# A new order of the engine lists in two stages of a sparse-attention block, without filler matmuls in the second

## The diff under test

The work stays the same, item by item, except that attend's three groups of filler matmuls (8, 9 and 3) are gone. In bridge the lists of TensorE, ScalarE and VectorE have a new order, and in attend those too; GpSimd's and SyncE's lists are untouched. In attend TensorE scores the far keys of a tile before it turns the probabilities of the tile before; gathers come earlier in relation to the other items; on ScalarE the copies OT(0) and OT(1) follow and precede other exponentials than before, and the last tile's normalising on VectorE comes ahead of the gate of tile 2.

```diff
@@ bridge, TensorE
             centre()
+            variance()
             rope_queries(1)
-            variance()
@@ bridge, ScalarE
+            shift_x1()
             exp_ln_table()
-            shift_x1()
             magnitude(0)
+            square_centred()
             exponential(0)
-            square_centred()
             logarithm(0)
...
+            gelu(0)
             keep_content(0)
-            gelu(0)
             keep_content(1)
@@ bridge, VectorE
             softplus(0)
-            turn_rope(0)
-            sum_rope(0)
             norm_hidden()
             local_products(0)
-            local_sums(0)
+            turn_rope(0)
+            hidden(0)
+            sum_rope(0)
             softplus(1)
+            hidden(1)
             turn_rope(1)
             sum_rope(1)
-            hidden(0)
+            local_sums(0)
+            hidden(2)
             local_products(1)
+            add_hidden()
             local_sums(1)
-            hidden(1)
-            hidden(2)
-            add_hidden()
@@ attend, TensorE
-            local_scores(0)
             gather(0)
             gather(1)
+            local_scores(0)
             gather(2)
             gather(3)
+            far_scores(0)
+            gather(4)
+            gather(5)
             turn_values(0, 0)
-            gather(4)
             turn_values(0, 1)
-            far_scores(0)
-            gather(5)
             gather(6)
             gather(7)
+            local_scores(1)
+            far_scores(1)
             probs_T(0, 0)
             probs_T(0, 1)
-            local_scores(1)
+            gather(8)
             probs_T(0, 2)
             probs_T(0, 3)
+            gather(9)
             turn_values(1, 0)
             turn_values(1, 1)
-            far_scores(1)
-            gather(8)
+            gather(10)
+            gather(11)
             weigh(0)
-            gather(9)
+            gather(12)
             project_out(0)
+            gather(13)
             turn_back(0)
-            gather(10)
+            local_scores(2)
             probs_T(1, 0)
             probs_T(1, 1)
-            gather(11)
             probs_T(1, 2)
             probs_T(1, 3)
-            local_scores(2)
             turn_values(2, 0)
             turn_values(2, 1)
             far_scores(2)
-            gather(12)
             weigh(1)
-            gather(13)
+            gather(14)
             project_out(1)
+            gather(15)
             turn_back(1)
-            gather(14)
+            local_scores(3)
             probs_T(2, 0)
+            far_scores(3)
             probs_T(2, 1)
-            gather(15)
             probs_T(2, 2)
             probs_T(2, 3)
-            local_scores(3)
             turn_values(3, 0)
             turn_values(3, 1)
-            far_scores(3)
             weigh(2)
             project_out(2)
             turn_back(2)
-            spin(nc, k, k.PS[:, 4, :], 8)
             probs_T(3, 0)
...
             weigh(3)
-            spin(nc, k, k.PS[:, 4, :], 9)
             project_out(3)
             turn_back(3)
-            spin(nc, k, k.PS[:, 4, :], 3)
@@ attend, ScalarE
-            keep_values(0, 0)
             keep_content(4)
-            keep_values(0, 1)
             keep_content(5)
             join_exps(0)
             keep_content(6)
             keep_content(7)
+            keep_values(0, 0)
+            keep_values(0, 1)
+            if b < B - 1:
+                next_deviations()
             copy_PT(0, 0)
...
             copy_PT(0, 3)
+            keep_content(8)
+            keep_content(9)
+            join_exps(1)
             keep_values(1, 0)
+            keep_content(10)
+            keep_content(11)
             keep_values(1, 1)
-            keep_content(8)
-            join_exps(1)
             copy_OT(0)
-            keep_content(9)
-            keep_content(10)
+            keep_content(12)
+            keep_content(13)
             copy_PT(1, 0)
             copy_PT(1, 1)
-            keep_content(11)
             copy_PT(1, 2)
             copy_PT(1, 3)
             keep_values(2, 0)
             keep_values(2, 1)
-            keep_content(12)
+            copy_OT(1)
             join_exps(2)
-            copy_OT(1)
-            keep_content(13)
-            if b < B - 1:
-                next_deviations()
             keep_content(14)
+            keep_content(15)
             copy_PT(2, 0)
             copy_PT(2, 1)
-            keep_content(15)
             copy_PT(2, 2)
             copy_PT(2, 3)
             keep_values(3, 0)
-            keep_values(3, 1)
             join_exps(3)
             copy_OT(2)
+            keep_values(3, 1)
@@ attend, VectorE
             keep_rope(0)
+            keep_rope(1)
             one_hots(2)
-            keep_rope(1)
             one_hots(3)
             keep_rope(2)
+            keep_rope(3)
             one_hots(4)
-            keep_rope(3)
             one_hots(5)
-            keep_rope(4)
+            if b < B - 1:
+                next_moments()
             join_max(0)
             one_hots(6)
+            keep_rope(4)
             keep_rope(5)
             one_hots(7)
             join_recips(0)
             keep_rope(6)
+            keep_rope(7)
             one_hots(8)
-            keep_rope(7)
             one_hots(9)
-            keep_rope(8)
             join_max(1)
             one_hots(10)
+            keep_rope(8)
             keep_rope(9)
             one_hots(11)
+            if b < B - 1:
+                norm_next()
+            one_hots(12)
             join_recips(1)
-            gate_out(0)
             keep_rope(10)
-            add_residual(0)
-            one_hots(12)
             keep_rope(11)
             one_hots(13)
+            gate_out(0)
             keep_rope(12)
+            one_hots(14)
+            add_residual(0)
+            one_hots(15)
+            keep_rope(13)
             join_max(2)
-            one_hots(14)
-            keep_rope(13)
-            if b < B - 1:
-                next_moments()
+            gate_out(1)
             join_recips(2)
-            gate_out(1)
-            one_hots(15)
             add_residual(1)
             keep_rope(14)
             keep_rope(15)
-            if b < B - 1:
-                norm_next()
             join_max(3)
-            gate_out(2)
-            add_residual(2)
             join_recips(3)
             join_norm(3, 0)
             join_norm(3, 1)
+            gate_out(2)
+            add_residual(2)
             gate_out(3)
             add_residual(3)
```

## The computation

```python
x  = L0_attn_x
xn = _layernorm(x)
s  = attention(xn)            # c_kv = xn @ W_dkv; an indexer scores all keys, top-k keeps 96 of them
                              # (64 local ones and 32 far ones); the keys and values of the 96 are gathered;
                              # scores = content + rotary part; softmax; weighted values; @ W_out
g  = silu(local_layers(xn))   # 2 layers: window attention over 64+64 tokens, then LayerNorm,
                              # h = a * gelu(g) with 341 hidden columns, residual
return x + s * g
```

## Baseline

| what | before |
|---|---|
| median of 3 runs | 1217.86 us (1214.5 to 1217.96) |
| profiled execution, time / span | 1213.2 us / 1211.4 us |
| TensorE busy | 913.1 us (75%) |
| VectorE busy | 637.5 us (53%) |
| ScalarE busy | 550.0 us (45%) |
| GpSimd busy | 270.2 us (22%) |
| granted TensorE clock, mean | 0.90 |
| DMA, mean | 32 GB/s |

### Its profile

How to read it: one execution, slowest core, us unless ns; L and a number is a source line. 1 busy time by engine, 2 the same in 40 slices (tenths; PEclk the granted TensorE clock), 3 DMA queues, 4 the chain that set the end, 5 groups by cost and what they waited for, 6 DMA issues and landing times. The chain is left out here.

```text
span 1211.4 us, 32222 instructions
## 1 busy us (share of the span) xinstructions
PE 913.1 (75%) x13863; PEld 558.7 (46%) x13892; DVE 637.5 (53%) x1271; ACT 550.0 (45%) x1570; POOL 270.2 (22%) x192
## 2 busy tenths in 40 slices
PE   3788877766698887657678898765668889777674
PEld 2253453654335354445433536354543534635453
DVE  2635975534163896433436399552424459754342
ACT  1265563334446565333335546533343655643334
POOL 0332620111041470010113165011103326301110
PEclk9999997988799998978779999888888999978787
DMA  7010103210010012311001000131000101022100
GB/s 277 1 32 9 23 20 69 50 38 5 6 29 3 10 23 37 78 32 29 5 5 32 1 18 15 36 86 32 22 6 3 32 9 23 20 51 57 39 5 6
DMA packets 80157, 38.65 MB, mean 32 GB/s; under 512 B 70864, under 2 KB 74960, under 8 KB 79696
## 3 DMA queue, kind: packets, MB, share of 16 engines
q1 hardware_dynamic: 80016, 36.60, 12.4%
HBM read 25.97 MB, written 1.18 MB: 22 GB/s over the span
## 5 line engine op out<-in xcount | busy, mean ns | idle before, releaser
L1496 PE MATMUL PS<-onehot,CX 128*32 128x256 bf16 x3840 | 142.4, 307 | 30.7 <-DVE onehot L1823 18.0
L1696 POOL TENSOR_TENSOR SC<-SC,jrec 128x1024 f32<-128x1024 f32 x24 | 46.4, 1953 | 463.3 <-DVE jrec L1845 463.3
L1496 PEld LDWEIGHTS PS<-onehot,CX 128*32 128x32 bf16 x3840 | 110.7, 108 | 56.0 <-issue 41.9
L1835 DVE TENSOR_TENSOR KA<-PS,consts 128x256 f32<-128x256 f32 x64 | 27.0, 422 | 181.5 <-PE PS L1496 115.5
L1717 ACT ACTIVATE KC<-PS 128x256 f32<-128x256 f32 x64 | 24.4, 386 | 173.0 <-PE PS L1496 172.8
L1823 DVE TENSOR_SCALAR onehot<-idxb,consts 128x1024 bf16<-128x1024 f16 x160 | 92.1, 627 | 17.8 <-DMA idxb<-idx_scratch 11.9
L761 ACT ACTIVATE S<-PS,nmax 128x128 f32<-128x128 f32 x256 | 89.8, 396 | 6.2 <-DVE nmax L1004 6.2
L1577 PE MATMUL PS<-OT,mo 128*128 128x128 f32 x64 | 17.1, 414 | 90.6 <-ACT OT L1751 90.6
L1725 ACT ACTIVATE SC<-PS,jbias 128x256 f32<-128x256 f32 x128 | 58.6, 485 | 50.5 <-DVE jbias L1841 50.5
L675 POOL TENSOR_TENSOR S<-S,rrec 128x1024 f32<-128x1024 f32 x32 | 61.0, 1905 | 79.4 <-DVE rrec L1009 79.4
L413 PE MATMUL PS<-hT,wts 128*128 128x512 f32 x128 | 72.3, 648 | 5.1 <-ACT hT L739 4.0
(11 more groups left out here) (228 smaller groups left out, 1936.5 us busy)
## 6 DMA issues: line engine op xcount, KB each, us to landing
idxb<-idx_scratch SPq DMA_DIRECT2D x64, 256.0 KB, 3.8
v<-v SPq DMA_DIRECT2D x56, 128.0 KB, 2.3
wts<-weights_dram SPq DMA_DIRECT2D x1, 2560.0 KB, 19.4
consts<-consts_dram SPq DMA_DIRECT2D x1, 2291.5 KB, 8.4
qs<-qa SPq DMA_DIRECT2D x32, 64.0 KB, 2.3
x_next<-x_dram SPq DMA_DIRECT2D x4, 256.0 KB, 5.0
out<-o_sb SPq DMA_DIRECT2D x16, 64.0 KB, 1.5
wts<-weights_dram SPq DMA_DIRECT2D x1, 682.0 KB, 10.4
```

The costliest lines, as they stand in the source:

```text
L1496: last = mm(bank[quarter(q), kind * 256:(kind + 1) * 256].rearrange("p (n t) -> p n t", t=16), k.CX[:, j, part, kind * 32:(kind + 1) * 32] ...
L1696: nc.gpsimd.tensor_tensor(part, part, scale.unsqueeze(2).broadcast_to([P, 4, COLS]), ALU.mult).then_inc(a.jnormed.sem, 1)
```

## Measured

The edit saved 9.7% of the run time.

The changed kernel takes 1097.72 us (median; 1095.13 to 1103.61) where the kernel before takes 1216.92 in the same runs: a ratio of 0.903, 95% interval 0.8988 to 0.9071.

The account below looks back on a forecast made before the run. No engine was taken as full: TensorE idles 43 us per pass, and list order decides when waits end. Per pass -11 - 8 - 2.5 - 1 + 3 = -19.5, four times -78: 1140 us, range 1108 to 1185.

Parts of the forecast that it names:

- The waits of the output projections for the copies lose 11 of 20.5 us: Attend: with OT(0) and OT(1) ahead of the exponentials blocking them, TensorE's waits for ScalarE's copies lose 11 us a pass.
- The earlier chain of one-hots, kept keys and maxima gives 8 us, and the fillers 1: Attend, per pass: the chain starts up to 10 us sooner, gaining 8 us; 1 us goes with the fillers behind turn_back(2).
- Bridge gains 2.5 us from the earlier hidden(0): Bridge: the second projection's 3.07 us wait shrinks by about 2.5 with hidden(0) moved ahead of three VectorE steps.
- The lower clock in the tail and in the next pass costs 3 us: Each pass's tail and the next one's start may run at the lower clock, adding 3 us per pass.
- TensorE's own work stays, so far more than 100 us can't go: Bridge and attend: TensorE's own work is unchanged, so the whole saving cannot be far more than 100 us.
- The strongest way to end slower: without fillers TensorE stays at half clock: Attend into next pass: half clock and an early item blocking an in-order list add 30 us per pass: 1260 us; slower 0.07.

## Looking back

### Why the prediction was wrong: about right on the waits in sum, wrong on the clock

The main cause of the measured outcome (1216.92 to 1097.72 us) is the new order of attend's lists: its four stages went from 523.2 to 415.9 us, 107 of the 119. The order gives TensorE a gather or the next tile's scores to do where it stood idle, above all for ScalarE's copies, and that pays twice: the waits go, and the clock, which fell with them, stays up. With the gathers beside two copy waits moved behind them, the new kernel took 1141.98 us; with fillers in those same waits, 1112.25. With the scores of two tiles put back behind the probabilities it took 1155.06. The removal of the fillers is not the cause: put back into the new order they left it at 1098.43 us, and taken out of the old one they left that at 1222.1 (1218.25 with them).

The forecast was 1140 us, with 1108 as its lowest time. Its steps, per pass:

- *The waits of the output projections for the copies lose 11 of 20.5 us.* Right. Over the four passes the idle time ahead of the projections fell from 90.6 to 43.9 us, 11.7 a pass. In a middle pass the first two went from 7.04 and 6.12 us to 0.30 and 0.15; the third, where the copies still stand behind the exponentials, stayed at 6.41 (7.33 before), as the order of the lists said. The 20.5 left out the fourth: without the nine fillers ahead of it, it grew from 1.74 to 3.80.
- *The earlier chain of one-hots, kept keys and maxima gives 8 us, and the fillers 1.* Nearly right in sum, but not by the parts. TensorE's time without work of its own was 46.5 us idle and 5.8 of fillers before, and 30.1 idle after: 22.2 less, of which 11.7 are the copies'. That leaves 10.5 for the 9 predicted, 5.8 of it the fillers' own time and 4.7 idle time. The waits that fell are, over the whole run, those of the turn back for the gate's product (15.2 to 3.8 us), for GpSimd's normalising (6.4 to 0.5) and for the residual (6.3 to 1.5); the one for one-hots hardly changed (18.0 to 14.7), and one for kept keys appeared (6.2). That the sum came out is partly luck.
- *Bridge gains 2.5 us from the earlier hidden(0).* Right in size by luck: the four stages took 110.35 us and now take 101.79, 2.1 a pass. The wait that was to go is still 2.73 us (3.07 before). TensorE's busy time in bridge fell by 1.4 us a pass, at a mean clock of 0.92 where it was 0.85; in the one pass of the new kernel where bridge's clock was 0.81 it took 26.95 us, against 27.52 before at 0.81.
- *The lower clock in the tail and in the next pass costs 3 us.* About right for TensorE's own work, that is its busy time without the fillers: in the new order it takes 73.9 us a pass without fillers and 70.8 with them. But the fillers took as much time as they gave, and the next project stages kept their length (541.3 us over four before, 540.5 after), so leaving the fillers out cost nothing.
- *TensorE's own work stays, so far more than 100 us can't go.* This is the step that failed: the sum has no term for the clock in the middle of the stage. In the third pass before, it went to 0.51 around each wait for copies and was 1.00 between them; in the new order it stays at 1.00 for 67 us in one stretch. TensorE's own work in attend fell from 78.5 us a pass (84.27 less 5.8 of fillers) to 73.9, and with the fillers in both orders from 78.5 to 70.8; the 3840 gather matmuls alone took 142.4 us before and 119.7 after. The forecast had this work unchanged but for the 3 us of the tail, and it got 4.6 shorter: that is 7.6 us a pass, 30 of the 42 us by which the forecast was too high.
- *The strongest way to end slower: without fillers TensorE stays at half clock.* It did not happen. The fillers stood only in the last part of the pass, and there they bought no time.

The clock isn't the whole of it either: of the 26.8 us that attend lost per pass, 4.6 are shorter work of TensorE's own. With fillers in the old order's copy waits its mean clock rose to 0.94 in a middle pass and the time fell only to 1206.69 us: the waits stayed, and TensorE's own work got only 1.5 us a pass shorter. In the new order, of the 44 us that the two uncovered waits cost, 30 came back with fillers that did nothing but hold the clock up.

The Trainium skill, "TensorE: Matmul & The Clock Gate", section "HAM oscillation — how this bites in real kernels", describes a matmul loop in which each wait for a DMA drops the clock, so that the work behind every wait starts slow, and advises to restructure that loop so that TensorE stays busy. Here the waits are for ScalarE and not for a DMA, and the traces agree: the clock was 0.51 around the waits and 1.00 between them, and over the second pass it was 0.92 with gathers beside the copies and 0.84 with the gathers behind them.

What stays open: how the gain divides between the earlier scores and the covered copies. Each was undone alone (57 and 44 us), and both act on the same waits and the same clock. Nor was bridge's new order run alone; its 8.6 us are read from the traces.

### What to carry to other kernels

When an engine with an in-order list waits for another at a fixed point (here 3.6 us of small copies), put independent work of that length between the producer and the consumer, and start the long chain (scores, maximum, exponentials) of the next tile before the short steps that finish the last one. On TensorE count such a wait twice: its own length, and the time that the matmuls around it lose at 1.2 GHz, read from the granted clock of the stretch. A forecast that keeps an engine's busy time needs the clock at which that time was measured. Fillers paid in one place and not in another, so they have to be timed where they stand: 14 in each of two waits gave 30 us back, and 20 at the end of a pass gave nothing.

### What the runs showed of the hardware that was not expected

- Two waits a pass were enough to move the clock of a whole stage: with 3.8 us of idle time ahead of two projections it went from 0.92 to 0.84 over a stage, and fillers in the two waits brought it back to 0.92. The 192 gather matmuls behind one wait took 7.30 us where they took 5.42 with fillers in it.
- Fillers in three waits of the old order gave 11.6 us back in all, in two waits of the new order 30. A higher mean clock did not tell the gain: it rose to 0.94 in a middle pass of the old order, and TensorE's own work in attend got 1.5 us a pass shorter there, against 5.2 in the new one with the copies uncovered. Why it is so little there, no run shows.
